# Second layer's shared network as three split fp32r products, with reordered index, carry, projection and expert stages

**Profile.** How to read it: one execution, slowest core, us unless ns; L and a number is a source line. 1 busy time by engine, 2 the same in 40 slices (tenths; PEclk the granted TensorE clock), 3 DMA queues, 4 the chain that set the end, 5 groups by cost and what they waited for, 6 DMA issues and landing times. The chain is left out here.

```text
span 4340.6 us, 64410 instructions
## 1 busy us (share of the span) xinstructions
PE 2989.1 (69%) x14601; PEld 2106.6 (49%) x14602; DVE 2846.3 (66%) x5056; ACT 1354.3 (31%) x3567; POOL 2250.4 (52%) x2595
## 2 busy tenths in 40 slices
PE   4879999999996489998200000000778989999988
PEld 2345555555564255555100000000465689999966
DVE  5979999999996664445444444444553278888842
ACT  1523333333331123222000000000232268888831
POOL 1367777777773430002777777776402733333354
PEclk9989999999997679999655555555858999999999
DMA  4857777777777630002666666666340278788843
GB/s 116 270 180 229 238 231 237 231 237 232 234 234 225 155 77 9 15 18 71 208 210 206 206 213 207 205 205 206 101 159 28 92 214 239 235 240 237 235 145 106
DMA packets 546190, 774.57 MB, mean 178 GB/s; under 512 B 65944, under 2 KB 444973, under 8 KB 546107
## 3 DMA queue, kind: packets, MB, share of 16 engines
q1 hardware_dynamic: 443099, 478.60, 34.4%
q0 software_dynamic: 103008, 294.97, 23.3%
HBM read 486.43 MB, written 286.91 MB: 178 GB/s over the span
## 5 line engine op out<-in xcount | busy, mean ns | idle before, releaser
L834 POOL DMA_INDIRECT xl<-xl_tab,gather_index x832 | 819.1, 985 | 263.9 <-issue 193.1
L1860 POOL DMA_INDIRECT mb<-xp_tab,max_gather_index x784 | 750.8, 958 | 240.5 <-issue 225.2
L1936 PE MATMUL agg_turned<-ident,last_max 128*128 128x128 f32 x2 | 0.7, 434 | 944.5 <-PEq L1780 944.5
L804 PE MATMUL segment_sum<-xl,same 128*128 128x260 f32 x1664 | 468.2, 405 | 24.3 <-ACT state L872 8.6
L1936 PEld LDWEIGHTS agg_turned<-ident,last_max 128*128 128x128 f32 x2 | 0.3, 202 | 945.2 <-issue 945.2
L772 PE MATMUL zp<-xl,ident 128*128 128x512 f32 x832 | 439.5, 610 | 17.9 <-DMA xl<-xl_tab,gather_index 9.2
L2697 POOL CAST ew_split<-ew_raw 128x256 fp32r<-128x256 f32 x458 | 211.3, 462 | 373.3 <-DVE ew_split L2655 225.7
L2583 PE MATMUL eh<-xt,ew_split 128*128 128x256 f32 x2736 | 397.8, 281 | 7.2 <-DVE xt L2659 7.2
L2568 PE MATMUL ey<-ew_split,eh_split 128*128 128x256 f32 x2736 | 394.5, 280 | 0.2 <-DVE eh_split L2673 0.2
L1888 DVE SCALAR_TENSOR_TENSOR mb<-mb,keep 128x256 f32<-128x256 f32 x672 | 326.4, 486 | 90.2
L775 PE MATMUL zp<-xr_hi,onehot 128*128 x832 | 385.4, 485 | 0.0
(11 more groups left out here) (444 smaller groups left out, 5946.0 us busy)
## 6 DMA issues: line engine op xcount, KB each, us to landing
soft_tab<-state SPq DMA_DIRECT2D x208, 528.0 KB
max_tab<-mb SPq DMA_DIRECT2D x112, 896.0 KB
ew_raw<-in_L_ffn_W1p SPq DMA_DIRECT2D x228, 256.0 KB, 4.8
ew_raw<-in_L_ffn_W2p SPq DMA_DIRECT2D x114, 256.0 KB, 5.3
ew_raw<-in_L_ffn_W2p SPq DMA_DIRECT2D x57, 512.0 KB, 6.2
dlb<-dl_tab SPq DMA_DIRECT2D x104, 256.0 KB, 3.5
slot_x<-slot_zeros SPq DMA_DIRECT2D x19, 768.0 KB, 20.0
xs<-slot_x SPq DMA_DIRECT2D x57, 256.0 KB, 3.8
```

What stands on the lines that cost most here:

```text
L804: nc.tensor.matmul(ob[t % 2][:, 0:XW], same[:, t, :], xl[:, k, t, :], start=True, stop=True).then_inc(s_o, 1)
L834: pool.indirect_dma_start(xl[:, k, t, :], None, xl_tab, bass.IndirectOffsetOnAxis(ix[:, k, t:t + 1], 0)).then_inc(s_row[k][t // HS], 16)
L1860: pool.indirect_dma_start(mb[:, b, t, :], None, xp_tab, bass.IndirectOffsetOnAxis(ix[:, b, t:t + 1], 0)).then_inc(s_mrow[b], 16)
```

**Timings so far.**

- Time, median of 3 runs: 4349.91 us (4346.91 to 4351.28)
- Profiled execution, its own time: 4342.27 us
- Its span: 4340.6 us
- TensorE busy: 2989.1 us (69%)
- VectorE busy: 2846.3 us (66%)
- ScalarE busy: 1354.3 us (31%)
- GpSimd busy: 2250.4 us (52%)
- Moved over the span: 774.57 MB, mean 178 GB/s

**Computes.**

```python
x = x + L0_gnn(layernorm(x))   # attention over edges, segment softmax and sum
x = x + L0_ffn(layernorm(x))   # shared MLP, and 2 of 4 small experts
x = x + L1_gnn(layernorm(x))   # relu(x @ W_proj.T), segment_max, two products, batch norm
x = x + L1_ffn(layernorm(x))

def L1_ffn(x, ...):            # D = 256, F = 1024, E = 8, K = 2
    shared = gelu(x @ W1s + b1s) @ W2s + b2s
    mask = top-2 of softmax(x @ Wr), normalised
    h = gelu(einsum('bsd,edf->bsef', x, W1p) + b1p)
    priv = einsum('bsef,efd->bsed', h, W2p) + b2p
    return shared + einsum('bsed,bse->bsd', priv, mask)
```

**Modification.**

- The shared network of the second layer splits its activations, hidden values and weights into a high fp32r part and a low remainder, and makes each product as three fp32r products (high by high, high by low, low by high). ScalarE makes the high parts after gelu, VectorE the low parts. The loops over groups are unrolled.
- In the routing stage the counts product stands behind step 1 of the first group, and the index work and the row normalisation of VectorE stand as pieces between the steps. In the last stage the sums stand between the steps too, the gathered rows lie in another buffer, and the weights are loaded during the first expert tile.
- 56 expert tiles instead of 57. The slots are zeroed in smaller pieces.
- In the index stage the copy of the destination rows and its product come later, and the end of the block waits for one store only; the other stores are waited for at the end of the projection.
- In the carry stage the load of X and the store of the carried rows are issued by ScalarE.
- The projection of the second layer is spread by one unit at a time among the other products.

```diff
-                store(sp, dst_rows, dp[:, :])
+                sp.dma_start(dst_rows, dp[:, :]).then_inc(s_drs, 16)
...
-                sp.wait_ge(stored, total["stored"])
+                sp.wait_ge(s_drs, 16)
...
                 for t, pp, s in ((dq, dps, s_dst), (sq, sps, s_src)):
                     for k in range(KQ):
+                        if t is dq and k == 2:
+                            last_dst()
                         for h in range(2):
...
                 nc.vector.tensor_reduce(cnt[:, :], cmp_[:, :, :], AX.X, ALU.add).then_inc(s_cnt, 1)
-                dve.wait_ge(s_dp, 32)
-                nc.vector.tensor_copy(dp[:, :], dp_i[:, :]).then_inc(s_dr, 1)
-                dve.wait_ge(s_dr, 1)
-                nc.vector.tensor_copy(dl_col[:, :], dp[:, EP - 1:EP]).then_inc(s_dr, 1)
...
                 dve.wait_ge(s_sel, KQ)
                 v.wait()
                 dve.sem_inc(s_sel, 1)
+
+                dve.wait_ge(s_dp, 32)
+                nc.vector.tensor_copy(dp[:, :], dp_i[:, :]).then_inc(s_dr, 1)
+                dve.wait_ge(s_dr, 1)
+                nc.vector.tensor_copy(dl_col[:, :], dp[:, EP - 1:EP]).then_inc(s_dr, 1)
...
+                sp.wait_ge(stored, total["stored"])
...
-                own_rows(0)
-                own_rows(1)
-                load(sp, X[:, 0:NT - 1, :], a["x"][0:(NT - 1) * P, :].rearrange("(t p) f -> p t f", p=P))
-                sp.wait_ge(s_tail, 1)
-                load(sp, X[0:TAIL, NT - 1, :], a["x"][(NT - 1) * P:N, :])
-                for g in range(2, SELF_FIRST + 2):
+                for g in range(NG):
                     own_rows(g)
-                sp.wait_ge(s_cr, KQ + 1)
-                store(sp, soft_carry[0:NE_T, :].rearrange("(q k) f -> q k f", k=KQ), crow[:, :, :])
-                for g in range(SELF_FIRST + 2, NG):
-                    own_rows(g)
-                sp.wait_ge(stored, total["stored"])
...
+                load(act, X[:, 0:NT - 1, :], a["x"][0:(NT - 1) * P, :].rearrange("(t p) f -> p t f", p=P))
+                act.wait_ge(s_tail, 1)
+                load(act, X[0:TAIL, NT - 1, :], a["x"][(NT - 1) * P:N, :])
                 act.wait_ge(s_ce, 1)
...
+                act.wait_ge(s_cr, KQ + 1)
+                store(act, soft_carry[0:NE_T, :].rearrange("(q k) f -> q k f", k=KQ), crow[:, :, :])
+                act.wait_ge(stored, total["stored"])
...
                     tiles = [(g - 1) * TU + j for j in XP_SLOTS.get(n, ())] if g else []
-                    fill += [("X", t, None) for t in tiles]
+                    for i, t in enumerate(tiles):
+                        fill.insert(1 + 2 * i, ("X", t, None))
+                    if n == 0 and g >= 2:
+                        fill.insert(1, ("Y", None, None))
                     for i in range(max(NPR, len(fill))):
                         if i < len(fill):
                             yield fill[i]
                         if i < NPR:
                             yield "C", m, i
...
-        MT = -(-(2 * NP + NE * (ST - 1)) // ST)
+        MT = (2 * NP + NE * (ST - 1)) // ST
...
+        TERMS = ((0, 0), (0, 1), (1, 0))
...
+                self.xs = sb("shxs" + tag, [P, 2, KF, 2 * GW], F32R, c=c)
+                self.hs = sb("shhs" + tag, [P, 2, 2, 2 * GW], F32R, c=c)
+                self.hf = sb("shhf" + tag, [P, 2, 2 * GW], c=c)
+
+            def split(self, c):
+                self.ws1 = sb("shws1" + self.tag, [P, 2, KF, FH], F32R, c=c)
+                self.ws2 = sb("shws2" + self.tag, [P, 2, NF, F], F32R, c=c)
...
+                for g in range(self.g0, self.g1):
                     for f in range(NF + 1):
                         if f < NF:
+                            if f == 0:
+                                pe.wait_ge(s_shxl, g + 1)
+                                if g == self.g0:
+                                    pe.wait_ge(s_shwl, self.w0 + 1)
                             for hf in range(2):
-
-                                done(pe, s_shr, (g * NF + f) * 2 + hf - 1 if f or hf else g * NF * 2)
+                                n = (g * NF + f) * 2 + hf
+                                if n >= 2:
+                                    pe.wait_ge(s_shr, n - 1)
                                 for k in range(KF):
-                                    m = nc.tensor.matmul(self.h_at(f, hf), self.w1[:, k, f * P:(f + 1) * P],
-                                                         XT[:, k, bass.ds(g * (2 * GW) + hf * GW, GW)],
-                                                         start=(k == 0), stop=(k == KF - 1))
+                                    for i, (w_, x_) in enumerate(TERMS):
+                                        m = nc.tensor.matmul(self.hp[:, hf, 0:GW], self.ws1[:, w_, k, f * P:(f + 1) * P],
+                                                             self.xs[:, x_, k, hf * GW:(hf + 1) * GW],
+                                                             start=(k == 0 and i == 0), stop=(k == KF - 1 and i == 2))
                                 m.then_inc(s_sh, 1)
                         if f >= 1:
                             q = f - 1
-                            done(pe, s_shr, (g * NF + q + 1) * 2)
-                            if q == 0:
-                                done(pe, s_syu, g)
+                            pe.wait_ge(s_shlo, g * NF + q + 1)
+                            if q == 0 and g:
+                                pe.wait_ge(s_syu, g)
+                            if q == 0 and g == self.g0:
+                                pe.wait_ge(s_shwl, self.w0 + 2)
...
-                                m = nc.tensor.matmul(self.yp[:, j, :], self.ht[:, q % 2, j * P:(j + 1) * P], self.w2[:, q, :],
-                                                     start=(q == 0 and j % 2 == 0),
-                                                     stop=(q == NF - 1 and (j % 2 == 1 or j == TU - 1)))
-                            m.then_inc(s_sh2 if q < NF - 1 else s_sy, 1)
...
+                                for i, (h_, w_) in enumerate(TERMS):
+                                    m = nc.tensor.matmul(self.yp[:, j, :], self.hs[:, q % 2, h_, j * P:(j + 1) * P], self.ws2[:, w_, q, :],
+                                                         start=(q == 0 and j % 2 == 0 and i == 0),
+                                                         stop=(q == NF - 1 and i == 2 and (j % 2 == 1 or j == TU - 1)))
+                            m.then_inc(s_sh2, 1)
...
+            def weights_high(self, act, n):
+                if n == 0:
+                    for k in range(KF):
+                        m = nc.scalar.activation(self.ws1[:, 0, k, :], self.w1[k], ACT.Copy)
+                else:
+                    m = nc.scalar.activation(self.ws2[:, 0, :, :], self.w2, ACT.Copy)
+                m.then_inc(s_shwh, 1)
+
+            def x_high(self, act, g):
+
+                if g > self.g0:
+                    act.wait_ge(s_sh, g * NF * 2)
+                nc.scalar.activation(self.xs[:, 0, :, :], XT[:, :, g * 2 * GW:(g + 1) * 2 * GW], ACT.Copy).then_inc(s_shxh, 1)
+
+            def act(self, act):
+
...
+                        if s >= 2:
+                            act.wait_ge(s_shlo, s - 1)
                         for hf in range(2):
-                            done(act, s_sh, (g * NF + f) * 2 + hf + 1)
-
-                            if f >= 2:
-                                done(act, s_sh2, g * (NF - 1) + f - 1)
-                            elif f == 0:
-                                done(act, s_sh2, g * (NF - 1))
-                            else:
-                                done(act, s_sy, g)
-                            nc.scalar.activation(self.ht[:, f % 2, hf * GW:(hf + 1) * GW], self.h_at(f, hf),
+                            act.wait_ge(s_sh, 2 * s + hf + 1)
+                            nc.scalar.activation(self.hf[:, f % 2, hf * GW:(hf + 1) * GW], self.hp[:, hf, 0:GW],
                                                  ACT.Gelu, bias=sbcol[:, f:f + 1]).then_inc(s_shr, 1)
...
+                        if s >= 2:
+                            act.wait_ge(s_sh2, s - 1)
+                        nc.scalar.activation(self.hs[:, f % 2, 0, :], self.hf[:, f % 2, :], ACT.Copy).then_inc(s_shhi, 1)
+                    if g + 1 < self.g1:
+                        self.x_high(act, g + 1)
...
+            def x_low(self, dve, g):
+                dve.wait_ge(s_shxh, g + 1)
+                nc.vector.tensor_tensor(self.xs[:, 1, :, :], XT[:, :, g * 2 * GW:(g + 1) * 2 * GW],
+                                        self.xs[:, 0, :, :].bitcast(F32), ALU.subtract).then_inc(s_shxl, 1)
+
+            def hidden_low(self, dve, g, f):
+                dve.wait_ge(s_shhi, g * NF + f + 1)
+                nc.vector.tensor_tensor(self.hs[:, f % 2, 1, :], self.hf[:, f % 2, :], self.hs[:, f % 2, 0, :].bitcast(F32),
+                                        ALU.subtract).then_inc(s_shlo, 1)
...
+                for g in range(self.g0, self.g1):
```

(186 more changed lines are left out.)

109 lines of the change are left out of this document (45 added, 64 removed).

**After the run.** Run time went down by 1.7%.

The changed kernel takes 4273.0 us (median of 4 runs, 4272.33 to 4273.64), the kernel before in the same comparison 4348.41 us (4 runs). The ratio is 0.9828 with a 95% interval of 0.9811 to 0.9845: 75.4 us less. The profiled execution took 4273.37 us, its span 4270.9 us.

The account below looks back on a forecast made before the run. Each saving was time off whatever ends its stage last, with GpSimd replacing TensorE at the end of the routing and last stages. Terms 18 + 27 + 12 + 11 + 8 + 5 = 81 us gave 4270 us, range 4235 to 4310.

Parts of the forecast that it names:

- the three small ones: Index stage no longer waiting for stores, 11 us; carry stage, 8 us; expert stage with one tile less, about 12 us.
- the spread projection removes short waits: 5 us: First-expert stage: spreading the second layer's projection among other products removes short waits, 5 us less.
- routing 27 us and last stage 18 us: Routing: first scatter some 14 us sooner, last scatter ends it, 27 us less; last stage: gathers take 147 us, 18 less.
- the forecast step: Shared network, routing and last stages: twelve products of 448 columns and 21 of 256, about 4.9 us, 1.1 us less.
- the term for GpSimd: Routing and last stages: GpSimd sets the end, its 98 scatters taking 134 us and its 98 gathers 128 us.
- The counter-case: Routing and last stages: output products wait fully for gelu, copy and subtraction; step 8.2 us, total 4435 us; slower 0.03.

**Why the prediction's sum came out, and two of its terms did not.**

The prediction had 4270 us in a range of 4235 to 4310 us; the change measured 4273.0 us. That the sum came out is luck: one term was 22.6 us too small, two others were together 21.5 us too large, and the three small ones together 10.8 us too large.

The main causes of the gain are two, and both take time from TensorE where it ended a stage. The first is the spread of the second layer's projection among the other products. Put alone into the kernel before, it took 29.2 us off (4342.87 to 4313.66 us), 39% of the 75.4 us. The second is the three fp32r products in place of a float32 one. With a float32 product put back into the changed kernel the routing stage and the last one took 44.4 us more; the new order and the splitting around the products cost 20.9 us, so that 23.5 us are left. The index stage gave 7.7 us, one expert tile less 7.2 us, the carry stage 5.3 us. These three are differences between stages and were not tried apart, but they follow their edits: with the spread alone, which leaves these stages as they were, they took 84.0, 684.4 and 90.4 us, and in the five traces of kernels that have these edits 74.2 to 75.0, 677.7 to 679.3 and 86.2 to 87.2 us.

**The step that failed first: "the spread projection removes short waits: 5 us".** It was 27.6 us in the trace. The product of each tile had waited 22.0 us in all for ScalarE's copy of the turned tile, in a stage of 419 us that TensorE ends; after the change that wait is 2.8 us. The trace before shows the 22.0 us if it is asked for the whole stage; in the 120 us from 1650 to 1770 us alone that wait is 4.9 us, about the size of the forecast term. The rest of the 27.6 us is in large part time that the profile does not count as idle: TensorE's busy time in the stage also fell from 383.3 to 374.5 us with the same products.

**The step that failed second: routing 27 us and last stage 18 us; measured 12.4 and 11.1 us.** Right were the forecast step (4.9 us, measured 4.94 us) and that GpSimd would end both stages: with two of three products left out the last stage stayed at 159.8 us, and the time fell by 8 us only. The first scatter came 17.3 us sooner, where 14 us were forecast. Wrong was the term for GpSimd, put at 134 us for 98 scatters and 128 us for 98 gathers: from first to last the scatters took 147.0 us (135.4 us before), the gathers 144.0 us (133.8 us before). So some 6 us of the gathers' miss are a reading of the trace before. Busy and idle time of the gathers alone were added, and a wait of 4.3 us for the sums and the small copies of row numbers between them were left out:

```profile
POOL sum_pi L2741 <- DVEq L2773: 4.3, 1, 4.3
```

The other 11.6 and 10.2 us came with the change. The new low parts are VectorE instructions with two operands in SBUF, and a scatter or gather that begins while such an instruction runs ends 0.81 to 0.86 us after it: this holds for each of the 45 that took over 1.1 us in the changed kernel. Begun 0.30 us into a subtraction of 1.09 us, it takes 1.65 us instead of 0.96 us; begun 0.70 us into it, 1.25 us; begun just before it, still 0.96 us. With another operation on the same operands it stayed at 1.66 us; with one operand in PSUM it was 0.96 us. The time above 0.96 us grew by 8.8 us over the scatters and by some 12 us over the gathers. Two of GpSimd's copies of row numbers stood in the same way, 0.77 and 1.98 us instead of 0.2 us, which is another 2.4 us of the scatters' 11.6 us. For the gathers 2.0 us came back, as GpSimd waited 2.3 us for the sums instead of 4.3 us. The Trainium skill, page "SBUF — State Buffer", section "Who interferes with whom", says that a VectorE instruction with two SBUF inputs contends with a GpSimd instruction that reads SBUF, and one with at most one such input, outside the two-port modes, does not; the trace agrees with both (1.65 and 0.96 us). The same section infers that a TENSOR_TENSOR leaves GpSimd's descriptor generation alone, because it takes only the read side. The measurement differs: the indirect transfers stood, and the measurement decides.

A second part of that miss is the end of the routing stage. From the end of the last scatter to the next stage 10.7 us pass, where the forecast (the stage 27 us shorter, the first scatter 14 us sooner) leaves 4.5 us of the 17.5 us before. GpSimd stands for 9.9 us of them:

```profile
3432.22 0.53 POOL L2795 MEMSET ew_raw<- 128x512 f32 x1 [9.89 <-POOLq L2406]
```

The trace's records of GpSimd's sequencer say what fills them: the last scatter ends at 3422.33 us and lands at 3423.74 us, and then a DRAIN, with which GpSimd closes the block, runs for 8.06 us, from 3423.92 to 3431.98 us. The kernel before has it too, 8.06 us long, but there it was over at 3476.66 us, before TensorE's last product of the stage ended at 3481.02 us. The change took TensorE from the end of the stage, and the drain came to stand there.

In the last stage the forecast also began from 165 us (145 us of steps and about 20 us around them), where the stage before took 170.9 us. From there the 18 us become 11.1 us: 5.9 us more to begin with, 16.0 us for the gathers, and 3.2 us less around them (15.8 us instead of 19 us).

A third part is a limit that the prediction put at nothing. Row sets that GpSimd moves wait for pieces of VectorE's work (in the last stage for the sums, in the routing stage for the normalised rows), and these pieces stand at every fourth step. That tie is a second limit right behind GpSimd: with the second operand of these subtractions in PSUM the gathers were free of 8.2 us of their excess, and the last stage became 0.3 us shorter, since the waits for the sums grew from 2.3 to 10.9 us. The same tie is why the fp32r products were worth more in this order than the prediction says, by which TensorE stops setting the end as soon as a step is 1.1 us shorter: with a float32 product in the same order the time was 4318.11 us, 45.1 us above the changed kernel, and the groups of 14 scatters began 24.1 to 24.3 us apart, which is four steps of 6.03 us. The new order and the extra work of splitting alone cost some 21 us in the two stages (234.0 and 180.5 us against 222.7 and 170.9 us before), and the faster products gave back 44 us.

**Smaller terms.** The index stage gave 7.7 us of 11 us: VectorE's idle time fell from 11.91 to 5.04 us, as the block still waits until SyncE has issued the penalty rows (5.42 us from 68.69 us, so up to 74.1 us). The carry stage gave 5.3 us of 8 us: the load of X, moved to ScalarE, held that engine up to 1385.12 us (10.36 us of it a wait for GpSimd's zeroing of the last tile, then 28.62 us of issuing), and an exponential that was ready at 1373.4 us started at 1385.17 us; this is read from the trace and was not tried apart. The expert stage gave 7.2 us where a tile is worth 11.6 us by the distance of the stores of two tiles; the first store of a tile came 35.3 us after the start of the stage instead of 30.9 us, with the loads of the shared weights issued in between. That these loads cause the 4.4 us was not tried.

**The counter-case**, products that wait in full for gelu, high copy and low subtraction (4435 us), did not come: in all four routing groups TensorE waited 10.1 us for the low parts of the hidden values, most of it (7.27 us) once, at the first output product behind the choice of the top two.

**What to carry to other kernels.**

A wait of half a microsecond that repeats with every tile should be summed over the whole stage whose engine it stops, before it is called small: here spreading it out was worth 29.2 us, more than the 23.5 us that were left of the faster products in 56 steps. When work is added to VectorE beside indirect transfers of GpSimd, count how many operands it reads from SBUF and lengthen GpSimd's chain accordingly. When another engine comes to end a block, add what closes that engine's part, which stood hidden before. When pieces of one engine's work are tied to every n-th step of another, the pace of n steps is a limit of its own, and taking away the limit in front of it earns only the small distance between the two.

**What the runs showed of the hardware.**

- An indirect scatter or gather took 0.96 us alone, 1.65 us when it began 0.3 us into a 1.09 us VectorE instruction with two operands in SBUF, and 2.55 us when it began 0.31 us into a 2.02 us one; all 45 long ones ended 0.81 to 0.86 us after that instruction. It made no difference whether this was TENSOR_TENSOR or SCALAR_TENSOR_TENSOR (15.2 and 15.3 us of excess over 98 scatters), and a second operand in PSUM removed it.
- The longer of the two issues that load X kept ScalarE's sequencer for 28.62 us, in a stretch in which SyncE and GpSimd moved rows too; in SyncE's sequencer before it took 20.59 us. Nothing else ran on ScalarE meanwhile.
- The DRAIN with which GpSimd closed the block of the routing stage took 8.06 us in all seven traces, behind 98 indirect scatters; the one at the end of the expert stage, behind a direct store, took 4.79 to 4.87 us.
- Three fp32r products in place of a float32 one were still faster: 12 of 448 columns took 2.43 us, where 4 float32 ones took 3.01 us, and 21 of 256 columns 2.51 us, where 7 float32 ones took 3.02 us (the trace counts each float32 product twice).
